# A graph attention kernel: a loop body of 8 octets in place of 16, and a copied index ring of two

## The edit

PERIOD, the number of steps in the loop body, goes from 16 to 8. The index ring `idx` gets 2 places (was 4) and the stretch buffers `windows` 2 (was 3). The search writes its indices into `idx_next`; three octets ahead of use, behind the wait for the gathers that used the place before, `index_of` copies them into the ring. The gather of the stretches waits for the new semaphore `idx_found`. The row numbers are counted 12 octets ahead (was 16). The waits for landed gathers move from the search to the copy.

```diff
--- before.py
+++ after.py
@@ -48,8 +48,7 @@
 CHUNK = 4
 STAGED = 16
 DIRECT = 4
-DIRECT_BUFFER = (0, 1, 0, 2)
-PERIOD = 16
+PERIOD = 8
 
 
 L_SCORES = 1
@@ -73,7 +72,8 @@
 
 AT_SEARCH = -6
 AT_STRETCH = -8
-AT_ROWS = -16
+AT_ROWS = -12
+AT_INDEX = -3
 
 
 class Step:
@@ -103,9 +103,6 @@
 
     def has_batch(self, lag):
         return (self.at - lag) % 2 == 0 and (self.looped or 0 <= self.at - lag < self.octets)
-
-    def has_odd(self, lag):
-        return self.has_iteration(lag) and (self.at - lag) // 4 % 2 == 1
 
     def has_iteration(self, lag):
         return (self.at - lag) % 4 == 0 and (self.looped or 0 <= self.at - lag < self.octets)
@@ -185,7 +182,8 @@
         top = sb("top", [P, 16])
         total = sb("total", [P, 16])
         share = sb("share", [P, 16])
-        idx = sb("idx", [P, 4, DEG], I32)
+        idx = sb("idx", [P, 2, DEG], I32)
+        idx_next = sb("idx_next", [P, DEG], I32)
         count_turned = sb("count_turned", [P, DEG])
         count_slot = sb("count_slot", [P, ITS * DEG])
         rows = sb("rows", [P, ITS, D])
@@ -252,11 +250,11 @@
             :, 24 * D:24 * D + SAMPLES].rearrange("p (k r) -> p k r", k=SAMPLE_TILES)
         ones = sb("ones", [SAMPLE_ROWS, P])
         flags = [sb(f"flags{i}", [P, n]) for i, n in enumerate((SAMPLES, WIN, WIN))]
-        win_row = sb("win_row", [P, 4])
-        win_idx = sb("win_idx", [P, 4], I32)
+        win_row = sb("win_row", [P, 2])
+        win_idx = sb("win_idx", [P, 2], I32)
         win_first = sb("win_first", [P, DIRECT])
         win_elem = sb("win_elem", [P, DIRECT], I32)
-        windows = sb("windows", [P, 3, 2 * WIN + DEG], I32)
+        windows = sb("windows", [P, 2, 2 * WIN + DEG], I32)
         below = sb("below", [P, 1])
         below_i = sb("below_i", [P, 1], I32)
         upto = sb("upto", [P, 1])
@@ -311,7 +309,7 @@
         tab_out = [sem(f"tab_out{i}") for i in range(-(-CHUNKS // 8))]
         samples_read = sem("samples_read")
         x_in = [sem(f"x_in{i}") for i in range(6)]
-        win_in = [sem(f"win_in{i}") for i in range(3)]
+        win_in = [sem(f"win_in{i}") for i in range(2)]
         found = sem("found")
         found_int = sem("found_int")
         bits_ok = sem("bits_ok")
@@ -321,6 +319,7 @@
 
 
         g_in = [sem(f"g_in{i}") for i in range(RING)]
+        idx_found = sem("idx_found")
         idx_ready = sem("idx_ready")
         q_ps = sem("q_ps")
         q_sb = sem("q_sb")
@@ -514,9 +513,9 @@
                 pool.wait_ge(win_elem_ready, u + 1)
                 for c, edges in enumerate((dst, src)):
                     pool.indirect_dma_start(
-                        out=windows[:, DIRECT_BUFFER[u], c * WIN:(c + 1) * WIN], out_offset=None,
+                        out=windows[:, u % 2, c * WIN:(c + 1) * WIN], out_offset=None,
                         in_=edges.rearrange("(n o) -> n o", o=1),
-                        in_offset=bass.IndirectOffsetOnAxis(ap=win_elem[:, u:u + 1], axis=0)).then_inc(win_in[DIRECT_BUFFER[u]], 16)
+                        in_offset=bass.IndirectOffsetOnAxis(ap=win_elem[:, u:u + 1], axis=0)).then_inc(win_in[u % 2], 16)
 
             for u in range(2):
                 gather_direct(u)
@@ -530,14 +529,14 @@
 
                 if not s.looped and s.at in (0, 12 + AT_STRETCH):
                     u = 2 + (s.at > 0)
-                    pool.wait_ge(idx_ready, u - 1)
+                    pool.wait_ge(idx_found, u - 1)
                     gather_direct(u)
                 if s.has_iteration(AT_STRETCH) and (s.looped or s.at >= 16 + AT_STRETCH):
-                    wait_apart(pool, idx_ready, s.iteration(AT_STRETCH) - 1, pool_passed)
+                    wait_apart(pool, idx_found, s.iteration(AT_STRETCH) - 1, pool_passed)
                     if not s.looped and s.at == 16 + AT_STRETCH:
                         pool.wait_ge(table_in, 64)
                     at = s.slot(AT_STRETCH, PERIOD) // OCTS_PER_IT
-                    gather_windows(s.iteration(AT_STRETCH), (0, 1, 0, 2)[at], at)
+                    gather_windows(s.iteration(AT_STRETCH), at, at)
                 wait_apart(pool, av_ps, s.octet(RING - 1), pool_passed)
                 if s.has_iteration(0):
                     wait_apart(pool, idx_ready, s.iteration(0) + 1, pool_passed)
@@ -918,14 +917,12 @@
                 V.tensor_scalar(win_elem[:, u:u + 1], win_first[:, u:u + 1], float(E - WIN), None, ALU.min
                                 ).then_inc(win_elem_ready, 1)
 
-            def even_landed(half):
+            def landed(u, half):
+
                 direct = 2 if not isinstance(half, int) else min(half + 1, 2)
-                dve.wait_ge(win_in[0], half * 16 + (16 + 16 * direct))
-
-            def odd_landed(b, times):
-                dve.wait_ge(win_in[1 + b], times * 16 + 32)
-
-            def search(u, h, buffer, at):
+                dve.wait_ge(win_in[u], half * 16 + (16 + 16 * direct))
+
+            def search(u, h, buffer):
 
                 dst_win = windows[:, buffer, 0:WIN]
                 src_win = windows[:, buffer, WIN:2 * WIN + DEG]
@@ -950,7 +947,12 @@
                     V.copy_predicated(src_win[:, 0:far], below_bits[:, b:b + 1].broadcast_to((P, far)),
                                       src_win[:, 1 << b:(1 << b) + far]).then_inc(shifted, 1)
                     wait_apart(dve, shifted, u * BITS + (BITS - b), dve_passed)
-                V.transpose(idx[:, at, :], src_win[:, 0:DEG]).then_inc(idx_ready, 1)
+                V.transpose(idx_next[:, :], src_win[:, 0:DEG]).then_inc(idx_found, 1)
+
+            def index_of(u, at):
+
+                wait_apart(dve, idx_found, u + 1, dve_passed)
+                V.tensor_copy(idx[:, at, :], idx_next[:, :]).then_inc(idx_ready, 1)
 
             elements_of(0)
 
@@ -968,11 +970,13 @@
                 if c in (2, 4, 6):
                     elements_of(c // 2)
                 if c == 8:
-                    even_landed(0)
-                    search(0, 0, 0, 0)
+                    landed(0, 0)
+                    search(0, 0, 0)
+                    index_of(0, 0)
                 if c == 12:
-                    dve.wait_ge(win_in[1], 32)
-                    search(1, 1, 1, 1)
+                    landed(1, 0)
+                    search(1, 1, 1)
+                    index_of(1, 1)
                 if c == 16:
                     V.memset(probs_diag[:, :, :, :], 0.0)
 
@@ -1025,6 +1029,11 @@
                     wait(dve, ff_ps, s.octet(L_H2 + 1))
                     V.scalar_tensor_tensor(h2[:, s.slot(L_H2, 2), :], ps[:, B_AV, :], c_("bo1", P),
                                            hT[:, s.slot(L_H2, RING), :], ALU.add, ALU.add).then_inc(h2_sb, 1)
+                if s.has_iteration(AT_INDEX) and (s.looped or s.at >= 8 + AT_INDEX):
+                    for lag in (5, 4, 3, 2):
+                        if s.has(lag):
+                            dve.wait_ge(g_in[s.slot(lag, RING)], s.round(lag) * (16 * OCT) + 16 * OCT)
+                    index_of(s.iteration(AT_INDEX), s.slot(AT_INDEX, PERIOD) // OCTS_PER_IT)
                 if s.has_iteration(L_WEIGHTS):
 
                     wait(dve, seedT_ps, s.iteration(L_WEIGHTS) + 1)
@@ -1153,19 +1162,9 @@
                                     ).then_inc(pooled_ok, 1)
                 if s.has_iteration(AT_SEARCH) and (s.looped or s.at >= 8 + AT_SEARCH):
                     u = s.iteration(AT_SEARCH)
-                    for lag in (10, 9, 8, 7):
-                        if s.has(lag):
-                            dve.wait_ge(g_in[s.slot(lag, RING)], s.round(lag) * (16 * OCT) + 16 * OCT)
-                    if not s.has_odd(AT_SEARCH):
-                        even_landed(s.round(AT_SEARCH))
-                        search(u, 0, 0, s.slot(AT_SEARCH, PERIOD) // OCTS_PER_IT)
-                    elif not s.looped and u < DIRECT:
-                        dve.wait_ge(win_in[2], 32)
-                        search(u, 1, 2, u)
-                    else:
-                        b = s.slot(AT_SEARCH, PERIOD) // RING
-                        odd_landed(b, s.group + (s.at - AT_SEARCH) // PERIOD)
-                        search(u, 1, 1 + b, s.slot(AT_SEARCH, PERIOD) // OCTS_PER_IT)
+                    par = s.slot(AT_SEARCH, RING) // OCTS_PER_IT
+                    landed(par, s.round(AT_SEARCH))
+                    search(u, par, par)
                 if s.has_iteration(AT_ROWS) and (s.looped or s.at >= 4 * DIRECT + AT_ROWS):
                     rows_of(s.iteration(AT_ROWS), s.slot(AT_ROWS, PERIOD) // OCTS_PER_IT)
 
```

## The computation

```python
h = x @ w_lin + b_lin
msg = h[edge_src]
pos = jnp.arange(e) - starts[edge_dst]
dense = jnp.zeros((n, 32, d)).at[edge_dst, pos].set(msg, mode='drop')
mask = jnp.zeros((n, 32), bool).at[edge_dst, pos].set(True, mode='drop')
xb = _mab(dense, dense, ..., mask)          # softmax(q k / sqrt(d)) v, residual, relu layer
xp = relu(xb @ pma_lin_w + pma_lin_b)
p = _mab(seed, xp, ..., mask)               # one row for each node
dd = _mab(p, p, ...)
out = layernorm(x + relu(nan_to_num(dd)))
```

## Where the time went without the edit

| | |
|---|---|
| time, median of 3 runs | 5673.76 us (5672.94 to 5680.96) |
| the profiled execution, its own time | 5680.93 us |
| its span in the trace | 5679.1 us |
| granted TensorE clock, mean | 0.792 |
| PE matmul busy | 3633.3 us (64%) |
| PE weight load busy | 2276.2 us (40%) |
| VectorE busy | 3071.1 us (54%) |
| ScalarE busy | 1170.1 us (21%) |
| GpSimd busy | 3058.7 us (54%) |
| DMA, instruction queues | 387 and 148 packets, 6.34 and 1.21 MB |
| instructions | 111476 |

### Profiler output for the unedited kernel

How to read it: one execution, slowest core, us unless ns; L and a number is a source line. 1 busy time by engine, 2 the same in 40 slices (tenths; PEclk the granted TensorE clock), 3 DMA queues, 4 the chain that set the end, 5 groups by cost and what they waited for, 6 DMA issues and landing times. The chain is left out here.

```text
span 5679.1 us, 111476 instructions
## 1 busy us (share of the span) xinstructions
PE 3633.3 (64%) x43268; PEld 2276.2 (40%) x43268; DVE 3071.1 (54%) x7087; ACT 1170.1 (21%) x2208; POOL 3058.7 (54%) x3236
## 2 busy tenths in 40 slices
PE   3566666666666666666666666666666666666666
PEld 2343444344434344434343434343434444433433
DVE  3455555555555555555555555555555555555555
ACT  1121212222222222222222221222222222222222
POOL 4455555555555555555555555555555555555551
PEclk6777878777887787788777878877878778778878
DMA  5122222222222222222222222222222222222220
GB/s 167 54 65 64 64 61 65 64 62 64 62 64 62 64 64 62 62 66 61 64 64 64 64 64 62 66 62 64 63 65 63 63 62 66 61 64 63 73 75 18
DMA packets 170764, 370.15 MB, mean 65 GB/s; under 512 B 56189, under 2 KB 109093, under 8 KB 170229
## 3 DMA queue, kind: packets, MB, share of 16 engines
q0 software_dynamic: 158032, 342.73, 21.4%
q1 hardware_dynamic: 11877, 19.76, 1.0%
q10 hardware_dynamic: 320, 0.10, 0.0%
HBM read 349.58 MB, written 16.32 MB: 64 GB/s over the span
## 5 line engine op out<-in xcount | busy, mean ns | idle before, releaser
L546 POOL DMA_INDIRECT gathered<-node_table,idx x3125 | 2961.1, 948 | 2407.1 <-PE ps L650 1115.0
L1026 DVE SCALAR_TENSOR_TENSOR h<-ps,cols,hT 128x512 f32<-128x512 f32 x391 | 293.6, 751 | 1784.2 <-PE ps L650 1359.1
L689 PE MATMUL ps<-h,ff_diag 128*128 128x512 f32 x782 | 542.1, 782 | 616.2 <-DVE h L1026 613.6
L741 PE MATMUL ps<-hT,qT 64*32 64x32 f32 x25088 | 406.8, 219 | 531.2 <-issue 526.6
L650 PE MATMUL ps<-probs_diag,gathered 128*64 128x128 f32 x6256 | 550.0, 329 | 106.5 <-issue 103.2
L638 PE MATMUL ps<-ident,gathered 128*128 128x128 f32 x3128 | 597.0, 350 | 30.9 <-DMA gathered<-node_table,idx 17.8
L741 PEld LDWEIGHTS ps<-hT,qT 64*32 64x32 f32 x25088 | 321.2, 119 | 704.9 <-issue 699.5
L763 ACT ACTIVATE xp_rows<-ps 128x512 f32<-128x512 f32 x391 | 233.4, 597 | 1775.3 <-PE ps L674 941.9
L638 PEld LDWEIGHTS ps<-ident,gathered 128*128 128x128 f32 x3128 | 493.0, 208 | 245.4 <-issue 232.2
L1175 DVE STREAM_TRANSPOSE probs_diag<-probs 32x512 f32<-32x512 f32 x784 | 548.9, 700 | 18.3
L650 PEld LDWEIGHTS ps<-probs_diag,gathered 128*64 128x64 f32 x6256 | 444.4, 184 | 268.2 <-issue 254.3
(11 more groups left out here) (193 smaller groups left out, 3461.7 us busy)
## 6 DMA issues: line engine op xcount, KB each, us to landing
gathered<-node_table,idx POOLq DMA_INDIRECT x3125
node_table<-gathered SPq DMA_DIRECT2D x24, 384.0 KB, 2.6
out_rows<-rows SPq DMA_DIRECT2D x5, 416.0 KB
win_table<-in_dst SPq DMA_DIRECT2D x1, 1716.0 KB
win_table<-in_src SPq DMA_DIRECT2D x1, 1716.0 KB
windows<-win_table,win_idx POOLq DMA_INDIRECT x94
rows<-in_x SPq DMA_DIRECT2D x2, 640.0 KB, 5.6
rows<-in_x SPq DMA_DIRECT2D x1, 768.0 KB, 7.6
```

What stands on the lines that cost most here:

```text
L546: pool.indirect_dma_start(out=gathered[:, s.slot(0, RING), t * ROW:(t + 1) * ROW], out_offset=None, in_=table, in_offset=bass.IndirectOffs ...
L689: pe.matmul(ps[:, B_FF, :], ff_diag[:, :], h2[:, s.slot(L_FF, 2), :], start=True, stop=True).then_inc(ff_ps, 1)
L741: mm = pe.matmul(ps[DEG * q:DEG * q + DEG, B_S + h, (PAIRS * par + p) * DEG:(PAIRS * par + p + 1) * DEG], qT[hi:hi + D, s.slot(L_SCORES - ...
L1026: V.scalar_tensor_tensor(h2[:, s.slot(L_H2, 2), :], ps[:, B_AV, :], c_("bo1", P), hT[:, s.slot(L_H2, RING), :], ALU.add, ALU.add).then_inc ...
```

## Forecast, written ahead of the run

The prediction took TensorE to bound the loop and added 136 us for 23 further loop turns (127 to 145 us), the rest being small: 5674 + 136 = 5810 us, range 5765 to 5850.

## Timing with the edit

Change in run time: +16.3%.

| | before | after |
|---|---|---|
| time, median of 8 runs each | 5680.1 us (5672.94 to 5687.74) | 6606.29 us (6600.57 to 6610.59) |
| ratio | | 1.1631, 95% interval 1.1619 to 1.1644 |
| span of the profiled execution | 5679.1 us | 6600.4 us |
| granted TensorE clock, mean | 0.792 | 0.743 |

The account below looks back on a forecast made before the run.

Parts of the forecast that it names:

- TensorE bounds the loop: Whole loop: TensorE sets the pace, its results ending the idle time of VectorE and GpSimd; 13.69 us per undisturbed octet.
- the pace of 13.7 us: Loop steps: an undisturbed octet takes 54.74 / 4 = 13.69 us, read from VectorE's repeated step.
- The gathers begin a step later, but GpSimd catches up before TensorE needs them: An iteration's first octet: gathers start 12 to 15 us later, but eight take 10 us, under an octet's 13.69; no cost.
- The earlier row counting moves work within idle time: Row numbers: counting them earlier, like the two stretch buffers, only moves work within idle time; no cost given.
- 23 further turns at 5.5 to 6.3 us: Branch back of the loop: 45 turns instead of 22, adding 127 to 145 us, all on TensorE's path.
- the shorter body stays in instruction memory: Loop branch, strongest opposing case: the branch costs nothing, removing the old 22 x 6.3 us; about 5535 us; faster 0.05.

## Afterwards

### Why the prediction was wrong

**The main cause.** GpSimd's gathers were made to wait for two things that VectorE now writes one step too late: the row numbers, counted at the end of the step 12 octets ahead, and the copy of the indices three octets ahead. GpSimd stood 13 to 21 us, then issued the gathers of two octets in one run of 21 us, and TensorE, which gets on at about one instruction in 0.7 us during much of such a run, came through only 3 us behind its end. With the row numbers 13 and the copy 5 octets ahead, all else as changed, the kernel took 5866.5 us in place of 6606.3: 740 of the 926 us are this cause. The runs were of 8 gathers again, and the idle time between TensorE's score products went back from 1570.4 to 569.3 us. That a run of gathers holds TensorE back is shown by its timing and by these products having no wait between them; what the two engines share is open.

**"TensorE bounds the loop": too coarse.** Its results end the waits, but its own busy time is 57% to 64%. Part of its time was stretched by GpSimd's runs, and that was to be seen before the change: 527 us of idle time marked "issue" in the score products, in pieces such as the one that ends 1.5 us after a run of gathers. And in 127 of 283 steps VectorE's first work was released not by TensorE but as "remote", nearly always 1.5 to 1.9 us behind a run of gathers, 4.3 to 6.2 us after TensorE's attention product had ended by the record (looked up from 2050 to 3190 us). So the pace of 13.7 us is in part that of GpSimd's issuing. I took it for TensorE's own and did not ask what the unexplained pieces had in common.

**"The gathers begin a step later, but GpSimd catches up before TensorE needs them": the step that failed.** The delay was seen, and its size was right in one iteration of two: the forecast said 12 to 15 us, the trace shows 13.3 us in one iteration and 20.6 us in the one with the turn. The cost was put at nothing and was about 700 us, 7.8 us in each of 90 iterations. It is also right that the rows came in time; TensorE waited 17.7 us in all for gathered rows. The mistake was to charge a late engine only for late data. Catching up meant 16 gathers without a rest, and that was what cost.

**"The earlier row counting moves work within idle time": wrong.** The counting of the row numbers, which the forecast calls earlier, had become later in steps counted back from its use, 12 octets ahead in place of 16, and so fell behind the moment at which GpSimd is free to gather the stretch. GpSimd takes its orders in sequence, so the gathers of the octet stood behind that stretch. Putting the row numbers alone back by one step gave only 76 us (6530.4 us), since the index copy, 0.7 us behind them, then held GpSimd for up to 18.7 us. Two late inputs hid each other.

**"23 further turns at 5.5 to 6.3 us": right.** With the loop of 16 put back into the changed kernel it took 6462.9 us, 143 us less, 6.2 us a turn; forecast were 127 to 145 us. That the price is the fetch of the body's first instructions was a reading of a gap. It gained support from the run with three quarters of the score products left out: there the instruction queue q8 carried 0.56 MB in place of 7.09, and the 4.7 us between scores and attention at the turn were gone. By the rhythm of the iterations a turn of the changed kernel costs 7.3 us, more than the 5.6 us before; why the two ways of counting differ was not looked into.

The Trainium skill, "Runtime: NRT & Kernel Launch", section "Instruction fetch mechanics", says that instructions are refilled in blocks of 16 KiB and that a taken branch out of the window held forces a fetch before execution goes on. The first agrees with the queue of the kernel before (6.34 MB in 387 packets, 16.4 KB each), the second with the gap at the turn. Where the body was cut to about 1000 records neither fetch nor gap was seen, so the start of the body then still lay in what TensorE holds.

**The way to the other side, "the shorter body stays in instruction memory": not the case here, but nearer than it looked.** TensorE's body of 8 steps has about 43268 x 2 / 391 x 8 = 1770 matmul and weight load records and was fetched at every turn; with three quarters of the score products gone it has about 1770 - 8 x 96 = 1000 and was not.

### What to carry to other kernels

When a change delays an engine that has slack, ask not only whether its data still come in time but what its work looks like when it catches up: compare the longest run of back-to-back transfers before and after, and see what the other engines do during one. When several inputs of one instruction queue come late within a microsecond, the profile puts the long wait down to one of them, here the row numbers, and the other hides behind it; move them all, or moving one will seem to show that it never mattered. And idle time marked as having no cause is a row to be explained before the pace is called an engine's own: look at what another engine was doing whenever it ended.

### What the runs showed of the hardware

- While GpSimd issues indirect gathers back to back (0.95 us each, 0.30 us apart), TensorE falls, 5 to 6 us into the run, to about one record in 0.7 us, whatever the record is, and gets free 1.5 us after the end of a run of 8, 1.8 us after one of 9, 2.9 us after one of 16 and 3.0 to 3.2 us after one of 17. This is so with 343 MB or 154 MB gathered, and with 7.09 MB or 0.56 MB of instructions in q8. Which part of the chip the two share stays open; that GpSimd's issuing or the number of rows does it follows by exclusion and was not tested alone.
- TensorE's results can reach the other engines late in such a run. With one more wait for GpSimd that cut its run (6732.4 us), VectorE stood 11.97 us and ScalarE 15.65 us, until 2.9 us after the end of the next run of 16, with a release that the profile calls "remote". TensorE's product for which VectorE waited is on record about 17 us earlier, at 2571.79. The same stands in the kernel before, where the run is of 8 and the lateness 4.3 to 6.2 us. Why the release comes so late is open.
- A loop body of about 1000 TensorE records turned without new instruction traffic in q8; one of about 1770 was fetched anew at each turn.
